# A four-layer transformer block on eight cores: the third layer's cross-attention from an unscaled query, the latent stage rebuilt, inverses by Ln and Exp

## The chip, the cores and the metric

One Trainium2 chip; the same program runs on 8 of its cores, each with one sequence of the batch (128 tokens of 128 features). The metric is the device time of a run in microseconds, taken on the slowest core. A profile is one execution on the chip, recorded by the hardware; times in it count from the start of the span of its core. Engines: PE is TensorE (PEld its weight loads), DVE is VectorE, ACT is ScalarE, POOL is GpSimd, SP is SyncE.

## What is computed

Four layers, each of an attention, a cross-attention to a context of 128 tokens and a feed-forward part, each with a layer norm before it and a sum behind it. All attentions have 16 heads of 8 features. Cut to what the change touches:

```
def layernorm(x): return (x - mean(x)) / sqrt(var(x) + 1e-5)
# layer 0, attention: queries, keys and values go to a latent of 32 per head
q, k, v = split(x @ c_attn_w.T + c_attn_b)
q_lat, k_lat, v_lat = (t @ w.T + b for each head)         # 8 -> 32
q_lat, k_lat = (t * cos + rotate_half(t) * sin)           # rope
att = softmax(causal((q_lat @ wqk_w.T + wqk_b) . k_lat * 32 ** -0.5))
y = (att . v_lat) @ l2o_w.T + l2o_b                       # 32 -> 8
out = y @ cproj_w.T + cproj_b
# layer 2, "attention": 128 steps of  h = tanh(xt + h @ Wh.T + bh)
# layer 2, cross-attention
q, k = layernorm(x) @ WQ.T, context @ WK.T
w = softmax(q . k / sqrt(128))                            # per head
out = exp((z_max + log(w . v')) / p) - shift) @ Wout.T
```

## The kernel before, in words

Everything is in SBUF; each core runs one straight program without loops on the chip. The Python functions make one stage each and append four programs (`vector`, `scalar`, `gpsimd`, `tensor`), which the block at the end (L1650 to L1680) runs one after the other on each engine. The order on an engine is the order of the code; between engines there are only waits on semaphores (`P.after`, `A.after`, `V.after`, `G.after` name a step of TensorE, ScalarE, VectorE, GpSimd). Stages by name: L0a, L0x, L0f, L1a, L1x, L1f, L2a, L2x, L2f, L3a, L3x, L3f (layer; a attention, x cross-attention, f feed-forward).

Weights are packed on the host into tensors of 128 rows (`COLUMNS`): C, L0, V0, X0, L1, X1, L2, L3, M2. SP issues one DMA each in this order (L1653 to L1661), x ahead of C and the context behind V0; the engines' programs wait on `loaded[...]`. All transfers are queued in the first 7 us.

`fill` (L224 to L227) issues matmuls of zeros, 512 columns each, whose results nobody reads; `FILLS` gives the number at each place. `fill_columns` (L229 to L233) does the same with 32 columns of weights and 320 of data.

`latent_stage` (L0a, from L591). `spread` (L602 to L608) lays the latent weights out by head, on VectorE for q, on GpSimd for k. TensorE: eight fills, normalise's turn (L239), fills `first`, q and k (L703, L704), fills `qk`, then for each of `q_lat`, `q_swap`, `k_lat`, `k_swap` four products with 128 rows (L716), with two small bias products between, the context's turn, the map with `wqk` (L731), the value parts (L733), four causal masks (L384), the joined value weights (L742), the scores by query on 32 rows each (L750), the value product (L755), four turned masks (L388), and then `by_key_tensor`: the scores once more, turned (L403), the shift by the row minimum (L414), sums (L421) and weighted values (L427). VectorE multiplies each rope bank by cos or sin (L631), adds q's two (L636), sums the bias, scales the map (L647), takes the minima (L464). GpSimd adds k's two (L690) and clears the value tables.

A by-key softmax: `by_query_tensor` (L394) makes scores with queries on the partitions, `by_key_lowest` reduces them to a minimum per row and head (L464), `split_lowest` (L448) writes it as two bfloat16 parts (on GpSimd for three groups of heads, on VectorE for the last), the shift subtracts it on TensorE in the turned scores, ScalarE takes Exp (L445). `by_key_result` (L468 to L473) takes the reciprocal of the summed bank on VectorE and multiplies.

`attention` (L777 to L885) is used for L0x, L1x, L2x, L3a, L3x: layer norm (`ln_vector`, `ln_scalar`, `ln_tensor`: statistics L197, L199, Ln and Exp for the inverse deviation L214, L216, normalise L203, turn L239, copy L208), query product L845, query scaled with bias into `qT` (L790, L792), scores, softmax, result. L2x ends with `gem_scalar` and `gem_vector` instead of `by_key_result`.

`recurrence` (L2a, from L1290): per step TensorE adds `wh` times the last state in four strips of 32 columns (L1353, 8 instructions), ScalarE takes Tanh (L1333), and two `fill_columns` follow. Behind the last step come the residual (L1365) and the states, turned (L1367), in one bank. VectorE meanwhile rounds the third layer's weights and prepares the experts' bias rows; it is idle from about step 99.

Of the kernel before, what the change touches and what calls it, by code (L numbers as in the profile page):

```python
# [25 lines left out]
H, HD = 16, 8  # L26
# [19 lines left out]
    "C": [("identity", 128), ("slot", SLOTS), ("head", H), ("less", 2), ("q_lat", LAT), ("q_swap", LAT), ("k_lat", LAT),  # L46
          ("k_swap", LAT)],
    "L0": [("wq", D), ("wk", D), ("q_b", 1), ("k_b", 1), ("q_lat_b", 1), ("q_swap_b", 1), ("k_lat_b", 1),
           ("k_swap_b", 1), ("v_b", 1), ("l2o_b", 1), ("cos", T), ("sin", T), ("l2o_all", 128)],
    "V0": [("causal", T), ("wqk", 128), ("wqk_b", 1), ("wv", D), ("l2o", ROUNDS * 128),  # L50
           ("cproj", D)],
# [8 lines left out]
    "L3": [("sq", D), ("sk", D), ("sv", D), ("so", D), ("sparse", T)] + CROSS +  # L60
# [8 lines left out]
FILLS = dict(start=8, first=8, qk=2, norm=7, mask=3, q=2, score0=0, score1=0, score2=0, turn0=0, turn1=0,  # L69
             weigh0=2, turn2=0, weigh1=0, turn3=2, step=2, experts=5, logits=1, memory=2, waves=6,  # L70
             keys=2, blend=10, ln=2, up=10, hidden=16, down=0, result=2, gem=3)
# [22 lines left out]
def build(nc, packs, rows_dram, x_dram, ctx_dram, out_dram, order):  # L94
    with ExitStack() as stack:
# [44 lines left out]
        keysT = {p: sb(f"keysT_{p}", [128, T]) for p in packs_with_context}  # L140
        probs, probsT = sb("probs", [128, ROUNDS, SLOTS, T]), sb("probsT", [128, ROUNDS, SLOTS, T])
# [249 lines left out]
        def by_query_tensor(pe, s, keys, filled):  # L391
            for g in range(ROUNDS):
                part = slice(LAT * g, LAT * g + LAT)
                pe.matmul(bank(g), qT[part], keys[part].rearrange("p j k -> p (j k)"), start=not filled, stop=True,  # L394
                          skip_group_check=True).then_inc(pe_done, P.step(f"{s}.scores{g}"))
# [61 lines left out]
        def by_key_gpsimd(pool, s):  # L457
            for g in range(ROUNDS - 1):
                split_lowest(pool, pool_done, G, s, g)

        def by_key_lowest(vec, s):
# [4 lines left out]
            split_lowest(vec, vec_done, V, s, ROUNDS - 1)  # L466
# [124 lines left out]
        def latent_stage():  # L591
            s, n = "L0a", new_stage()
            q_lat, k_lat, q_swap, k_swap, q_map = (scratch[:, j] for j in range(5))
            parts, joined, value_bias = scratch[:, 5], scratch[:, 6, 0:128], small[:, 4:5]
            v_heads, bias_parts, bias_heads = scratch[:, 12, 0:H], scratch[0:LAT, 12, 16:16 + H], scratch[:, 12, 32:32 + H]
            bias_sum = small[:, 5:6]
            qk = [scratch[:, 7, 0:128], scratch[:, 7, 128:256]]
            ropes = [("q_lat", q_lat), ("q_swap", q_swap), ("k_lat", k_lat), ("k_swap", k_swap)]
            by_head_weights = {name: scratch[:, 8 + i] for i, (name, _) in enumerate(ropes)}

            def spread(engine, done, steps, names):

                engine.wait_ge(loaded["C"], 16)
                for name in names:
# [74 lines left out]
            def gpsimd(pool):  # L679
                spread(pool, pool_done, G, ("k_lat", "k_swap"))  # L680
                for p in values:
                    last = pool.memset(values[p][:], 0.0)
# [1173 lines left out]
```

## Time and profile before

| | us |
|---|---|
| three runs | 222.14, 223.54 (median), 224.01 |
| the profiled execution | 223.06 |
| its spans, by core | 216.9 to 220.6 |
| first stage's last matmul starts, by core | 26.2 to 29.9 |
| recurrence, core 6 | 85.3 to 154.8 |

The span runs from a core's first instruction to its last. In a timeline a row is: start, duration, engine, line, operation, what is written from what, shapes, count of merged instructions, and in brackets the idle time before with what ended it. A chain is followed back from the last instruction, at each step to what released it or to the one before it on its engine.

### The profile page before, as it was taken

Reading aid. Unit: us, or ns where it says so; the run is one execution under the profiler, and the core shown is the slowest. Engines: PE = TensorE matmul, PEld = TensorE weight load, DVE = VectorE, ACT = ScalarE, POOL = GpSimd, SP = SyncE. Lnnn points to the kernel's source line nnn. Section 1 sums busy time; section 2 is a strip of 40 time slices with the busy share of each in tenths; the row PEclk is TensorE's granted clock in tenths of the full one; section 3 lists DMA queues with packets and bytes.
Section 4 is the critical chain, followed back from the end, with each engine's and each line's share of the span. In section 5 each row is a group of like instructions: output and inputs, shape, how many; then the busy total and the mean of one; then the engine's idle time right before and its main releaser. Section 6 shows DMA issues by size and latency. Waiting matters only on the chain.

```text
span 220.4 us, 5782 instructions; the slowest of 8 cores (216.9 to 220.6 us)
## 1 busy us (share of the span) xinstructions
PE 201.0 (91%) x2516; PEld 106.5 (48%) x2516; DVE 108.9 (49%) x289; ACT 80.7 (37%) x285; POOL 31.2 (14%) x70
## 2 busy tenths in 40 slices
PE   6599999999999898999999999999999998998983
PEld 1287766675547343333334333333474373844531
DVE  1756745453745671620430999000243863546554
ACT  3022443378414344333332333333445451317330
POOL 0812214906902000100000100000020000200000
PEclk9799999999999999999999999999999999999999
DMA  6999950000000000000000000000000000000000
GB/s 68 306 327 324 328 202 3 1 3 1 0 0 4 0 3 0 3 1 3 3 3 3 0 3 4 3 3 0 3 3 0 0 0 3 3 0 0 0 0 13
DMA packets 1759, 8.96 MB, mean 41 GB/s; under 512 B 195, under 2 KB 707, under 8 KB 1347
## 3 DMA queue, kind: packets, MB, share of 16 engines
q1 hardware_dynamic: 1734, 8.60, 13.1%
q8 instruction: 19, 0.31, 0.6%
q14 instruction: 6, 0.05, 0.1%
HBM read 8.54 MB, written 0.07 MB: 39 GB/s over the span
## 4 chain that ended last, share of the span: by engine, by line
PE 78%; DVE 11%; ACT 3%; issue 3%; DMA 2%; POOL 1%; SPq 0%; DVEq 0%; POOLq 0%
PE psum L233 16%; PE psum L1353 14%; PE psum L227 9%; PE psum L414 5%; PE psum L1584 3%; PE psum L421 2%; DMA weights_C<-in_C 2%; PE psum L394 2%; PE psum L427 2%; PE psum L716 2%; DVE normed L203 2%; PE psum L262 1%; PE psum L239 1%; PE psum L1594 1%; PE psum L845 1%
## 5 line engine op out<-in xcount | busy, mean ns | idle before, releaser
L233 PE MATMUL psum<-zeros 128*32 128x320 bf16 x254 | 54.9, 297 | 0.0
L227 PE MATMUL psum<-zeros 128*128 128x512 bf16 x157 | 42.0, 403 | 1.0 <-DVE zeros L614 1.0
L1353 PEld LDWEIGHTS psum<-scratch,weights_L 128*32 128x32 f32 x1016 | 20.0, 108 | 43.6 <-ACT scratch L1333 43.2
L1333 ACT ACTIVATE scratch<-psum 128x1 f32<-128x1 f32 x128 | 21.9, 171 | 48.0 <-PE psum L1353 47.4
L1353 PE MATMUL psum<-scratch,weights_L 128*32 128x1 f32 x1016 | 30.8, 181 | 2.0
L227 PEld LDWEIGHTS psum<-zeros 128*128 128x128 bf16 x157 | 15.3, 104 | 16.4 <-issue 3.4
L445 ACT ACTIVATE probs<-psum 128x512 f32<-128x512 f32 x20 | 10.9, 598 | 18.8 <-PE psum L414 18.8
L464 DVE TENSOR_REDUCE lowest<-psum 128x4 f32<-128x512 f32 x20 | 12.4, 683 | 6.8 <-PE psum L394 4.8
L233 PEld LDWEIGHTS psum<-zeros 128*32 128x32 bf16 x254 | 15.7, 96 | 0.0
L183 ACT ACT_TABLE_LOAD x12 | 15.4, 1283 | 0.9 <-PEq L1852 0.7
L197 DVE BATCH_NORM_STATS2 stats<-psum 128x6 f32<-128x128 f32 x10 | 3.0, 300 | 23.6 <-PE psum L1367 17.4
L452 POOL CAST lowest<-lowest 128x4 bf16<-128x4 f32 x15 | 2.8, 186 | 79.3 <-DVE lowest L464 78.1
L414 PE MATMUL psum<-minus,lowest 128*128 128x128 bf16 x160 | 10.8, 220 | 1.2 <-POOL lowest L454 1.2
L214 ACT ACTIVATE log_var<-moments,ln_eps 128x1 f32<-128x1 f32 x12 | 3.5, 294 | 22.0 <-DVE moments L199 21.6
L560 POOL TENSOR_TENSOR key_blocks_L<-keysT_L,weights_C 128x512 f32<-128x512 f32 x4 | 4.2, 1039 | 50.8 <-DVE keysT_L L547 30.0
L414 PEld LDWEIGHTS psum<-minus,lowest 128*128 128x128 bf16 x160 | 9.0, 98 | 2.9 <-POOL lowest L454 1.8
L421 PE MATMUL psum<-probs,sum_blocks 128*32 128x128 f32 x160 | 8.4, 276 | 0.0
L470 DVE RECIPROCAL inversesT<-psum 128x128 f32<-128x128 f32 x4 | 3.8, 958 | 8.9 <-PE psum L421 8.9
L1584 PE MATMUL psum<-weights_M,normedT_padded 128*128 128x512 f32 x16 | 7.6, 610 | 0.0
L239 PE MATMUL psum<-weights_C,normed 128*128 128x128 f32 x10 | 3.1, 309 | 4.3 <-DVE normed L203 4.1
L338 ACT ACTIVATE probs<-psum,lowest 128x128 f32<-128x128 f32 x16 | 5.6, 379 | 3.4 <-DVE lowest L352 3.4
L203 DVE TENSOR_SCALAR normed<-psum,moments,rstd 128x128 f32<-128x128 f32 x10 | 4.1, 409 | 5.2 <-ACT rstd L216 5.2
(391 smaller groups left out, 298.7 us busy)
## 6 DMA issues: line engine op xcount, KB each, us to landing
weights_L<-in_L SPq DMA_DIRECT2D x1, 2369.0 KB, 20.2
weights_M<-in_M SPq DMA_DIRECT2D x1, 2248.0 KB, 26.1
weights_X<-in_X SPq DMA_DIRECT2D x1, 1089.0 KB, 12.9
weights_L<-in_L SPq DMA_DIRECT2D x1, 613.0 KB, 10.1
weights_V<-in_V SPq DMA_DIRECT2D x1, 512.5 KB, 7.2
weights_X<-in_X SPq DMA_DIRECT2D x1, 463.0 KB, 8.8
weights_L<-in_L SPq DMA_DIRECT2D x1, 384.0 KB, 13.6
weights_L<-in_L SPq DMA_DIRECT2D x1, 324.0 KB, 5.8
```

The lines of the kernel that those rows point to most:

```text
L183: act.preload_act_table_set(name)
L203: vec.tensor_scalar(normed[:], source, moments[:, 0:1], rstd[:], ALU.subtract, ALU.mult).then_inc(vec_done, V.step(f"{s}.xn"))
L227: pe.matmul(target, zeros16[:], over_slots(zeros16[:])[:, 0:target.shape[-1] // T], start=True, stop=True)
L233: pe.matmul(psum[32 * j:32 * j + 32, n, 0:5 * 64], zeros16[:, 0:32], zeros16[:, 0:64].unsqueeze(1).broadcast_to([128, 5, 64]), start=True, ...
L338: last = act.activation(probs[:, g, j], score_bank(g, j), ACT.Exp, bias=lowest[:, h:h + 1], scale=-1.0, accum_out=sums[:, h:h + 1])
L414: last = pe.matmul(scores_of(g)[:, j], lowest16[:, part, h:h + 1].broadcast_to([128, T]), minus16[:], start=False, stop=part == 1, skip_gr ...
L421: last = pe.matmul(psum[LAT * j:LAT * j + LAT, 2, 0:128], sum_blocks[:, LAT * g:LAT * g + LAT], probs[:, g, j], start=first, stop=g == ROU ...
L445: act.activation(probs[:, g].rearrange("p j k -> p (j k)"), bank(TURNED[g]), ACT.Exp, scale=-1.0).then_inc(act_done, A.step(f"{s}.exp{g}"))
L464: vec.tensor_reduce(lowest[:, SLOTS * g:SLOTS * g + SLOTS], slots(bank(g)), AXIS_X, ALU.min).then_inc(vec_done, V.step(f"{s}.lowest{g}"))
L1333: act.activation(states[:, t:t + 1], bank(2)[:, t:t + 1], ACT.Tanh).then_inc(state_made, 1)
L1353: last = pe.matmul(psum[32 * j:32 * j + 32, 2, t:t + 1], W("L2", "wh", 32 * j, 32), states[:, t - 1:t], start=False, stop=True, skip_group ...
L1584: pe.matmul(hidden_bank(e), normedT, W("M2", "experts", e * 2 * EH, 2 * EH), start=False, stop=True).then_inc(pe_done, P.step(f"{s}.hidden ...
```

## The change

1. Packs: C shrinks to 134 columns; Q (264 columns: wq, wk, biases) and U (289: the k latent weights turned, l2o, wv, v bias) are new and are issued by ScalarE ahead of its first table load; R (512: rope weights by slot, zero-padded) is new; L0 keeps the tables `both`, cos, sin; V0 shrinks to 320 columns. SP's order is x, C, context, R, L0, V0, rows, then as before.
2. `latent_stage`: `spread` goes, the rope products run per group on 32 rows. q's two ropes come as halves of one layout (`both` holds cos and sin), so that no sum is needed and the map adds them. k's sum moves from GpSimd to VectorE. The value path becomes a product of weights (`mixed`, `joined`). The map's bias and the value bias go to ScalarE; TensorE makes the bias in 16 small instructions behind the softmax. Masks come ahead of the scores, the value product ahead of the map.
3. `by_key_inverses`: Ln and Exp with scale -1 on ScalarE in place of the reciprocal, for L0a, L0x, L1x and L3a.
4. L2x is `unscaled_attention`: the query is not normalised. `centred` is the centring matrix times the query weights, times -scale; the query of the residual and of 120 states is summed within the recurrence (`raw_query_step`, each in place of a step's fills), the last eight columns behind it. Minima of unscaled scores are multiplied by the inverse deviation in `split_lowest`; the turned scores use a query multiplied by the turned inverse deviation.
5. FILLS: start 8 to 9, first and qk gone, new lines 3 (was norm 7, in L0f), experts 5 to 4, result 2 to 1, new rstd 1 and scaled 1.

```diff
-        def split_lowest(engine, done, steps, s, g):
+        def split_lowest(engine, done, steps, s, g, scale=None):
             span = slice(SLOTS * g, SLOTS * g + SLOTS)
             engine.wait_ge(vec_done, V.after(f"{s}.lowest{g}"))
+            if scale is not None:
+                engine.wait_ge(act_done, A.after(f"{s}.rstd"))
+                engine.tensor_scalar(lowest[:, span], lowest[:, span], scale, None, ALU.mult).then_inc(
+                    done, steps.step(f"{s}.scaled{g}"))
+                engine.wait_ge(done, steps.after(f"{s}.scaled{g}"))
...
+        def by_key_inverses(act, s):
+            act.wait_ge(pe_done, P.after(f"{s}.summed"))
+            act.activation(log_sums[:], summed_bank, ACT.Ln).then_inc(act_done, A.step(f"{s}.log_sums"))
+            act.wait_ge(act_done, A.after(f"{s}.log_sums"))
+            act.activation(inversesT[:], log_sums[:], ACT.Exp, scale=-1.0).then_inc(act_done, A.step(f"{s}.inversesT"))
         def by_key_result(vec, s):
-            vec.wait_ge(pe_done, P.after(f"{s}.summed"))
-            vec.reciprocal(inversesT[:], summed_bank).then_inc(vec_done, V.step(f"{s}.inversesT"))
             vec.wait_ge(pe_done, P.after(f"{s}.weighed"))
-            vec.wait_ge(vec_done, V.after(f"{s}.inversesT"))
+            vec.wait_ge(act_done, A.after(f"{s}.inversesT"))
...
+            def rope(pe, name):
+                for g in range(ROUNDS):
+                    part = slice(LAT * g, LAT * g + LAT)
+                    last = pe.matmul(rope_banks(name)[:, g], W("R", name, part=part), qk[name[0] == "k"][part],
+                                     start=True, stop=True, skip_group_check=True)
...
+                pe.wait_ge(loaded["R"], 16)
+                pe.wait_ge(act_done, A.after(f"{s}.q"))
+                rope(pe, "q_first")
+                rope(pe, "q_second")
...
+        def raw_query_step(pe, s, t, states):
+            if t == 72:
+                pe.matmul(bank(0, 128), W("L3", "centre"), W("L2", "xq"), start=True, stop=True).then_inc(
+                    pe_done, P.step(f"{s}.centred"))
+            elif t == 80:
...
+            elif t == RAW_AT:
+                pe.matmul(raw_bank[:, 0:RAW_AT], centred[:], states[:, 0:RAW_AT], start=False, stop=True,
+                          skip_group_check=True).then_inc(pe_done, P.step(f"{s}.raw_first"))
...
+        def unscaled_attention(s, before, o, keys, table, key_ready, tail):
...
+                def query(vec):
+                    vec.wait_ge(pe_done, P.after(f"{s}.turn"))
+                    vec.tensor_tensor(qT[:], raw_qT[:], turn_bank, ALU.mult).then_inc(vec_done, V.step(f"{s}.q"))
+                by_key_lowest(vec, s, rstd_column, query)
...
+            def tensor(pe):
+                pe.wait_ge(vec_done, V.after(f"{s}.raw"))
+                key_ready(pe)
+                by_query_tensor(pe, s, keys, False, raw_qT)
+                fill(pe, bank(4), FILLS["rstd"])
+                pe.wait_ge(act_done, A.after(f"{s}.rstd"))
+                pe.transpose(turn_bank, rstd_wide[:], ident).then_inc(pe_done, P.step(f"{s}.turn"))
+                fill(pe, bank(4), FILLS["scaled"])
+                pe.wait_ge(vec_done, V.after(f"{s}.q"))
+                pe.wait_ge(act_done, A.after(f"{s}.residual"))
+                by_key_tensor(pe, s, lambda g, j: qT[LAT * g:LAT * g + LAT],
+                              lambda g, j: keys[LAT * g:LAT * g + LAT, j], table)
...
-                    fill_columns(pe, 6, 1, FILLS["step"])
+                    if not raw_query_step(pe, "L2x", t, states):
+                        fill_columns(pe, 6, 1, FILLS["step"])
...
-                pe.matmul(out_bank(n), ident, residual[:], start=True, stop=False)
+                pe.wait_ge(vec_done, V.after("L2x.raw_taken"))
                 pe.wait_ge(state_made, T)
+                pe.matmul(raw_bank[:, RAW_AT:T], centred[:], states[:, RAW_AT:T], start=False, stop=True,
+                          skip_group_check=True).then_inc(pe_done, P.step("L2x.raw_last"))
...
                 sync.dma_start(weights["C"][:], packs["C"]).then_inc(loaded["C"], 16)
+                sync.dma_start(context[:], ctx_dram).then_inc(loaded["ctx"], 16)
+                sync.dma_start(weights["R"][:], packs["R"]).then_inc(loaded["R"], 16)
                 sync.dma_start(weights["L0"][:], packs["L0"]).then_inc(loaded["L0"], 16)
                 sync.dma_start(weights["V0"][:], packs["V0"]).then_inc(loaded["V0"], 16)
-                sync.dma_start(context[:], ctx_dram).then_inc(loaded["ctx"], 16)
```

## Rows read from the trace of the kernel before

**Rows 1.** Spans of two of the eight cores and their mean granted TensorE clock.

```profile
core 0: 216.9 us, clock 0.999
core 6: 220.6 us, clock 1.000
```

**Rows 2.** Chain of waits, core 6, to 26 us: start us, us, engine, line.

```profile
6.80 3.41 PE psum L227 x8
14.67 1.98 PE psum L716 x16
20.35 1.10 PE psum L750 x32
21.87 0.86 PE psum L388 x4
23.83 1.89 PE psum L414 x32
```

**Rows 3.** Timelines of cores 6 and 0: the first stage's last matmul.

```profile
29.91 0.43 PE L771 MATMUL psum<-weights_V,resultT 128*128 128x128 f32 x2
...
26.24 0.42 PE L771 MATMUL psum<-weights_V,resultT 128*128 128x128 f32 x2
```

**Rows 4.** Core 6: one DMA issue; then issues with KB and us to landing.

```profile
2.08 0.43 SPq L1656 DMA_DIRECT2D weights_V<-in_V  x1
...
weights_M<-in_M SPq DMA_DIRECT2D x1, 2248.0 KB, 26.3
weights_V<-in_V SPq DMA_DIRECT2D x1, 512.5 KB, 7.0
```

**Rows 5.** DMA, core 6: 2 to 4 us; instruction queue, 24 to 26.

```profile
DMA packets 226, 0.20 MB, mean 99 GB/s; under 512 B 24, under 2 KB 215, under 8 KB 226
...
q8 instruction: 1, 0.02, 2.7%
```

**Rows 6.** Timeline of weight loads, core 0, 6.4 to 9 us.

```profile
6.54 1.53 PEld L227 LDWEIGHTS psum<-zeros 128*128 128x128 bf16 x8
8.18 0.41 PEld L703 LDWEIGHTS psum<-normedT_padded,weights_L 128*128 128x128 f32 x2
```

**Rows 7.** Timeline, core 6: VectorE in the first stage.

```profile
7.64 2.12 DVE L624 TENSOR_SCALAR scratch<-weights_C,weights_L 128x16 f32<-128x16 f32 x1
13.14 0.75 DVE L631 SCALAR_TENSOR_TENSOR scratch<-psum,weights_L 128x512 f32<-128x512 f32 x1 [1.68 <-PE psum L716]
15.18 0.69 DVE L636 TENSOR_TENSOR scratch<-scratch 128x512 f32<-128x512 f32 x1
```

**Rows 8.** Timeline, core 6: ends of two cross-attentions.

```profile
40.49 0.96 DVE L470 RECIPROCAL inversesT<-psum 128x128 f32<-128x128 f32 x1 [2.41 <-PE psum L421]
41.41 0.60 PE L227 MATMUL psum<-zeros 128*128 128x512 bf16 x2
...
165.19 0.28 ACT L1444 ACTIVATE log_sums<-psum 128x128 f32<-128x128 f32 x1 [1.07 <-PE psum L421]
```

**Rows 9.** Timeline, core 6: fills ahead of the hinge layer's turn.

```profile
43.18 1.69 PE L227 MATMUL psum<-zeros 128*128 128x512 bf16 x7
43.54 0.41 DVE L203 TENSOR_SCALAR normed<-psum,moments,rstd 128x128 f32<-128x128 f32 x1
```

**Rows 10.** Timeline, core 6: end of the recurrence, then the third cross-attention.

```profile
150.06 0.24 PE L1353 MATMUL psum<-scratch,weights_L 128*32 128x1 f32 x8
152.80 0.43 PE L233 MATMUL psum<-zeros 128*32 128x320 bf16 x2
154.81 1.28 ACT L183 ACT_TABLE_LOAD   x1
159.90 2.48 DVE L464 TENSOR_REDUCE lowest<-psum 128x4 f32<-128x512 f32 x4 [1.23 <-PE psum L394]
160.66 0.19 POOL L452 CAST lowest<-lowest 128x4 bf16<-128x4 f32 x1 [38.35 <-DVE lowest L464]
161.18 2.28 PE L414 MATMUL psum<-minus,lowest 128*128 128x128 bf16 x32 [0.38 <-POOL lowest L454]
```

More of the change, by code:

```diff
@@ L649, in vector @@
+                vec.wait_ge(vec_done, V.after(f"{s}.k_swap"))
+                vec.tensor_tensor(k_lat, k_lat, k_swap, ALU.add).then_inc(vec_done, V.step(f"{s}.k_turned"))
                 by_key_lowest(vec, s)
@@ L699, in tensor @@
                 ln_tensor(pe, s, 0)
[L700 to L701 removed]
+                pe.wait_ge(loaded["Q"], 16)
                 pe.wait_ge(vec_done, V.after(f"{s}.xnT"))
[L703 to L705 removed]
@@ L730, in tensor @@
-                pe.wait_ge(vec_done, V.after(f"{s}.q_turned"))
-                pe.matmul(bank(5), W("V0", "wqk"), q_lat, start=True, stop=True).then_inc(pe_done, P.step(f"{s}.map"))
-                for g in range(ROUNDS):
-                    last = pe.matmul(slots(bank(4))[:, g], slots(by_head_weights["k_lat"])[:, g], W("V0", "wv"), start=True,
-                                     stop=True)
-                last.then_inc(pe_done, P.step(f"{s}.parts"))
-                pe.wait_ge(act_done, A.after("masks"))
@@ L737, in tensor @@
-                pe.wait_ge(act_done, A.after("contextT"))
-                pe.wait_ge(vec_done, V.after(f"{s}.bias_heads"))
-                by_key_masks(pe, causal16, range(ROUNDS))
-                pe.wait_ge(act_done, A.after(f"{s}.parts"))
-                for r in range(ROUNDS):
-                    last = pe.matmul(joined_bank, slots(parts)[:, r], slots(W("V0", "l2o"))[:, r], start=r == 0,
-                                     stop=r == ROUNDS - 1)
-                last.then_inc(pe_done, P.step(f"{s}.joined"))
@@ new lines, in tensor @@
+                last.then_inc(pe_done, P.step(f"{s}.joined"))
+                pe.wait_ge(act_done, A.after(f"{s}.joined"))
+                pe.matmul(value_bank, normedT, joined, start=True, stop=True, skip_group_check=True).then_inc(
+                    pe_done, P.step(f"{s}.v"))
+                pe.wait_ge(loaded["V0"], 16)
+                pe.wait_ge(vec_done, V.after(f"{s}.q_second"))
+                for half, turned in enumerate((q_first, q_second)):
+                    last = pe.matmul(map_bank[64 * half:64 * half + 64], W("V0", "wqk"), turned, start=True, stop=True,
+                                     skip_group_check=True)
@@ L747, in tensor @@
+                last.then_inc(pe_done, P.step(f"{s}.map"))
+                pe.wait_ge(act_done, A.after("masks"))
+                by_key_masks(pe, causal16, (1, 2, 3))
+                pe.wait_ge(vec_done, V.after(f"{s}.k_swap"))
+                by_key_turned_masks(pe, causal16, range(ROUNDS))
+                pe.wait_ge(act_done, A.after(f"{s}.q_map"))
+                by_key_masks(pe, causal16, (0,))
+                pe.wait_ge(vec_done, V.after(f"{s}.k_turned"))
                 for j in range(SLOTS):
@@ L1292, in recurrence @@
             n = new_stage()
+            stage_of[s] = n
             states = scratch[:, 0, 0:T]
@@ L1717, in _swap, with _by_slot @@
     return w.reshape(LAT // 2, 2, -1)[:, ::-1].reshape(w.shape)
-def _by_head(w):
-    return np.tile(w.T, (H, 1))
+def _by_slot(w):
+    out = np.zeros((ROUNDS, SLOTS, HD, SLOTS, LAT), w.dtype)
+    for j in range(SLOTS):
+        out[:, j, :, j] = w.T
+    return out.reshape(128, 128)
 def lay_out(i):
```

322 lines of the change are left out of this document (182 added, 140 removed).

## The prediction

> **What bounds the kernel now.** I read the spans of the cores first, then the chain of waits from the left, then the timelines of the stretches that the diff touches, and last the DMA view. The profiled execution took 223.06 us; its slowest core, core 6, spans 220.6 us, so 2.5 us lie around the span, and I take them as fixed. It stands 0.2% under the 223.54 us median of the three runs. Core 0 spans 216.9 us [rows 1], 3.7 us less, and its first stage's last matmul starts 3.7 us earlier (26.24 against 29.91 us) [rows 3]: all that parts the cores happens in the first stage. After it the kernel is one chain without slack, and a microsecond saved on it is a microsecond saved.
>
> In the first stage (`latent_stage`) the chain is TensorE's own queue: eight fills until 10.21 us, the rope products (16 instructions of the last two names alone 1.98 us), the scores, the value product and the turned masks, the shifts [rows 2]. No weight arrives late there: the 512 KB pack V0 is issued at 2.08 us and lands 7.0 later, at 9.1 [rows 4]. Fills cost 0.43 us each on core 6 (3.41 for eight) [rows 2], which is 512 columns at the lower level, 1.2 GHz; on core 0 eight fit between 6.54 and 8.18 us [rows 6], 0.2 us each, the level of 2.4 GHz. Each came after a pause of some 2 us. So short pauses can leave TensorE at the lower level for a while, on some cores.
>
> **The first stage.** The change removes the eight fills ahead of q and the two behind k, VectorE's and GpSimd's spreading of the latent weights by head, the parts product and the bias chain on VectorE. The latent weights come ready by slot (pack R). A rope product becomes four pairs of instructions on 32 rows each. The nearest rows are the 32 score instructions of 32 rows, 1.10 us [rows 2], 0.034 each, so 8 per name cost 0.3 us and all four 1.1 us, where the old eight cost about 1.0 per name.
>
> With q free at about 7 us, the data becomes the limit. Up to the tables (pack L0) seven transfers of 128 rows are queued: x, C, ctx, R and L0 on SP, Q and U on ScalarE, 920 KB in 896 packets. By packets: in 2 to 4 us 226 small packets kept the engines busy [rows 5], so 16 engines pass 113 per us; 896 take 7.9 us from about 2 us, which is 9.9 us. By bytes: the old 1,040 KB up to V0 landed by 9.1 us, 7.1 us from 2 us on, 146 KB per us; 920 KB take 6.3 us, which is 8.3 us. I take 9.3 us and keep 8.3 to 9.9 for the range. Two DMA issues now stand ahead of ScalarE's table load: 0.43 us each, as on SP [rows 4]. The load of 1.28 us [rows 10] then ends by 3 us, when x itself has barely landed, so they cost nothing; if x came a microsecond sooner they would still not show, since C and Q are behind it. The ctx load moves ahead of R and L0 on SP's queue: its 128 packets are in the count. No row shows ScalarE's DMA queue. The Trainium skill, page "DMA: Bandwidth & Descriptors", section "Issuing engines are not separate DMA queues", says that transfers issued by different engines run on the same 16 engines and interleave, so a second issuing engine saves only issue time. By that rule the tables land as by my count of packets, nothing earlier, and the sum below would be 0.6 us longer; that a packet of another queue passes through a busy stretch at all is in the instruction queue's row [rows 5].
>
> From the tables on VectorE sets the pace: four rope instructions of 0.75 us and now also the key's sum of 0.69 [rows 7], which GpSimd did before: 9.3 + 3.0 + gaps of 0.2 = 12.5 us for the last rope. Behind it come four turned masks and one mask, 512 columns each, five times 0.21 us at 2.4 GHz or 0.43 at 1.2 [rows 2, 6], 1.1 or 2.1 us; the key's sum ends under them. The query's map, its bias on ScalarE and the other masks lie beside the key's ropes. Then the scores: 1.10 us [rows 2], or 2.2 at the lower level. TensorE is sparsely used from 5 to 12 us, so I take the middle of the two levels: 12.5 + 1.6 + 1.65 = 15.8 us for the end of the scores, against 21.45 [rows 2]: 5.7 us gained. With tables at 8.3 us and the full clock it is 13.7 us, 7.7 gained; with 9.9 us and 1.2 GHz 17.4, 4.0 gained.
>
> After the scores the value product and the turned masks (until 22.73, 1.28 us) are gone. The shifts ended at 25.72 [rows 2], 4.27 us after the scores. Now the fourth waits for four reductions, 2.48 us [rows 10], the split in two, 0.4, and runs 0.5: 3.4 us, 0.9 gained. At the end of the stage TensorE is already later than the inverse; the bias now costs 16 instructions of one column, by the eight of a recurrence step (0.24 us [rows 10]) 0.4 to 0.5 us: 0.4 lost, which also eats what the faster inverse would bring here. Sum of the stage: 5.7 + 0.9 - 0.4 = 6.2 us.
>
> VectorE's pauses go too: a TENSOR_SCALAR of 16 elements took 2.12 us [rows 7] while GpSimd cleared tables. The clearing now starts at once and could hold VectorE's own memsets by up to 0.5 us; x lands later than that, so I count nothing.
>
> **The inverse as Ln and Exp.** RECIPROCAL takes 0.96 us [rows 8] and the product waits for it. Two ScalarE instructions of 0.28 us [rows 8] and a hand-over of 0.1 take 0.66: 0.3 us sooner. In the two cross-attentions with a bias row TensorE arrives with its last fill, so one fill less (0.21 us) is what counts: 0.25 us each for L0x and L1x, 0.4 for L3a, where TensorE was early. ScalarE has nothing else to do there. Both functions are in the set already loaded. Together 0.9 us (bounds 0.4 to 1.2).
>
> **Other fills.** Seven fills end at 44.87 us though the normalised tile is ready at 43.95 [rows 9]; with three they end by 43.9, and 0.65 us goes until ScalarE's table load would be late next. One fill of five less ahead of the experts' turn: 0.2 us. Sum 0.85.
>
> **The third cross-attention.** Before: from the table load at 154.81 us, 1.28 us long, through statistics, normalising, turning, query product, scaling and scores to the shifts, 161.18 to 163.46 us [rows 10]: 8.65 us. Now the unscaled query is ready from the states, so the four score products (1.1 us) and the first reduction run under the table load, and the centre, the turned residual and 120 of 128 columns are done within the recurrence. What remains after the load: Ln 0.3, Exp over 128 columns 0.3, a turn 0.35, the product 0.35 on VectorE (157.5 us). VectorE waits for that turn with three reductions queued behind it, 0.62 each [rows 10], and its split, now of three small steps, 0.6: 160.0 us; the last shift 0.6 more: 160.7. GpSimd's split grows from two steps of 0.2 [rows 10] to three, 0.7 to 0.85 us a group, and could delay the third shift by 0.2: 160.9 us. Gain 2.6 us (bounds 1.8 to 3.0: from the shift taking its old 2.28 after the last key scores, to no GpSimd delay). The key scores, from 157.6 to 158.7, are inside.
>
> In the recurrence five steps carry a 128-column product instead of two fills of together 0.43 us [rows 10]; such a pair of instructions takes 0.43 too [rows 3]. I count 0, up to 0.3 lost. The waits added there, on VectorE's copies, have many steps of lead. The last eight columns add a short product ahead of the states' sum, 0.1 us, hidden by the table load.
>
> **Sum.** 6.2 + 0.9 + 0.85 + 2.6 = 10.5 us; 223.06 - 10.5 = 212.5. The slowest of eight cores counts, and a wait for code like that behind a slow core may come again, so I add 0.4: 212.9 us.
>
> **Rivals.**
> Early tables: two queues overlap the cost of a packet, tables at 8.3 us, TensorE soon at 2.4 GHz. For it: the rate by bytes. Against: the rate by packets. 2.0 us better: 210.9 us.
> Late and slow: tables at 9.9 us or after, and 1.2 GHz through masks, scores and into the shifts (the fills of core 6). The scores end at 17.4 us, and 32 shifts at half speed add up to 1.9 us more: 2.6 us worse on average, 215.5 us, at worst 216.5.
> The third layer gives nothing: the reductions and GpSimd's third step take the place of what is removed. Against it: reductions were there before, behind a later start. 2.6 us back: 215.5 us.
> Slower: ScalarE's queue is starved. SP queues everything at the start, and its last pack, M2, lands 26.3 us after its issue [rows 4]; if the engines served SP's ring first, Q and with it the first product would wait for some 30 us, where q began at 10: 20 us later, so 223.06 + 20 - 4.4 (the gains outside the stage) = 239 us. It decides against the change from a landing of Q after some 17 us on. Against it: an instruction packet came through in the middle of the load [rows 5]. The Trainium skill, page "DMA: Bandwidth & Descriptors", section "Queues, rings and completion order", says that an engine takes its rows in turn; by that rule, with which the instruction row agrees, this case is out.
>
> **How the numbers follow.** Forecast 0.50, early tables 0.15, late and slow 0.22, third layer 0.08, starved 0.02, and 0.03 for a mix that ends within 1% (about what a measurement of this kernel tells from no change). All but the last two are below 220.8 us: faster 0.95, same 0.03, slower 0.02. The range reaches from a little below the early case, 209.8, to the worst of the slow clock, 217.0.
>
> **What would show it.** Right: the scores of the first stage end at 15 to 17 us on the slowest core, chain on VectorE's ropes before them; `L0a.out` near 24 us; no RECIPROCAL of 128 columns; the shifts of L2x end some 6 us after the table load starts, and the recurrence's period is unchanged. Wrong: Q landing behind 8 us, fills or masks at 0.43 us beyond 16 us, a step of the recurrence longer than before, or VectorE idle between the reductions of L2x until long after the turn.

## The result, and the profile after

The changed kernel takes 215.88 us (median of four runs, 215.38 to 216.04) against 223.77 us: a ratio of 0.969, 95% interval 0.9656 to 0.9724. (Executions in which one die's cores show a lower clock are left out of the ratio, so it is not the quotient of these two medians.) A later series of seven runs of it gave a median of 215.84 us (213.75 to 216.35). The profiled execution took 215.98 us; its slowest core, core 7, spans 214.2 us. So 1.8 us lie around the span, where the prediction fixed 2.5.

The forecast was 212.9 us, 3.0 too low. A ledger by stage shows where that is. A stage is taken from the start of one layer's statistics on VectorE to the next one's, from core 6 before to core 7 after; the last column is a core after the change whose TensorE kept its clock in that stage (core 5).

| stage | before, core 6 | after, core 7 | gain | forecast gain | core 5 after |
|---|---|---|---|---|---|
| start to the end of L0a | 30.38 | 25.57 | 4.81 | 6.2 | 25.00 |
| L0x | 12.04 | 13.85 | -1.81 | 0.25 | 11.76 |
| L0f (hinge) | 6.72 | 6.08 | 0.64 | 0.65 | 6.08 |
| L1x | 11.62 | 11.30 | 0.32 | 0.25 | 11.29 |
| L2a (recurrence) | 73.40 | 73.92 | -0.52 | 0 | 73.91 |
| L2x | 11.68 | 9.19 | 2.49 | 2.6 | 9.19 |
| L2f (experts) | 15.07 | 14.86 | 0.21 | 0.2 | 14.86 |
| L3a | 12.51 | 12.17 | 0.34 | 0.4 | 12.17 |
| around the span | 2.5 | 1.8 | 0.7 | 0 | |

The other stages agree within 0.1 us. Everything behind L0x came as worked out, but for the recurrence. What was lost is in the first 39 us, up to the end of L0x, and it differs from core to core:

```profile
core 1: 211.5 us, clock 0.984
core 4: 212.8 us, clock 0.997
core 7: 214.2 us, clock 0.984
```

The next rows are the timeline of TensorE in core 1, then that of weight loads and of TensorE in core 7: start us, length us, instruction, count, and in brackets the idle time before it with what ended it. They answer to [rows 2, 3].

```profile
7.72 2.09 PE L699 MATMUL psum<-scratch,weights_R 32*128 32x128 f32 x32 [1.06 <-DMA weights_R<-in_R]
11.19 1.98 PE L736 MATMUL psum<-scratch,weights_V 128*64 128x512 f32 x4
15.54 1.17 PE L749 MATMUL psum<-scratch 32*128 32x128 f32 x32
```

```profile
19.62 0.22 PEld L423 LDWEIGHTS psum<-probs,sum_blocks 128*32 128x32 f32 x3
21.17 0.12 PEld L423 LDWEIGHTS psum<-probs,sum_blocks 128*32 128x32 f32 x3 [1.33 <-issue]
```

```profile
13.71 1.17 PE L749 MATMUL psum<-scratch 32*128 32x128 f32 x32
...
24.89 0.42 PE L773 MATMUL psum<-weights_V,resultT 128*128 128x128 f32 x1
...
26.61 3.17 PE L229 MATMUL psum<-zeros 128*128 128x512 bf16 x7
```

Core 1: the rope products take 2.09 us and the query's map 1.98 (on core 2 1.17 and 1.08), so TensorE runs at 1.2 GHz there, and the scores begin at 15.54 us. On core 7, where the map takes 1.08, they begin at 13.71; but in the middle of one group of weighing products TensorE stands still for 1.33 us with nothing to wait for that the program names ("issue"). Then it is at half clock: seven fills of L0x take 3.17 us, where they take 1.68 on core 5. The granted clock (the column ahead of the last two) in stretches of core 1, then of core 7:

```profile
8.00:13.00 5.00, 4.62 (x46) 2.74 (x46) 2.75 (x4) 0.73 (x3) 0.00 (x0) 0.50 0.98 299
15.00:20.00 5.00, 4.60 (x97) 3.65 (x96) 3.17 (x8) 1.33 (x3) 1.16 (x6) 1.00 1.07 363
```

```profile
20.00:22.00 2.00, 0.94 (x21) 0.63 (x19) 0.00 (x0) 0.34 (x2) 0.00 (x0) 1.00 1.00 331
22.00:24.00 2.00, 2.00 (x17) 1.56 (x16) 0.29 (x1) 0.51 (x2) 0.00 (x0) 0.82 0.99 314
24.00:30.00 6.00, 5.99 (x18) 3.27 (x18) 0.89 (x3) 2.53 (x9) 1.04 (x1) 0.50 0.93 318
```

So each core pays mainly in one of two places: a lower clock before the scores (cores 0, 1 and 3 to 6), or a wait for instructions with a lower clock behind it (cores 2 and 7). Core 0 pays for the first and falls to half clock in L0x as well, without that wait. The last column of the windows, GB/s, shows that the weights stream at some 300 or more through all of it. The kernel before has such a wait too, shorter, in core 6 (timeline of TensorE):

```profile
27.53 0.31 PE L421 MATMUL psum<-probs,sum_blocks 128*32 128x128 f32 x4 [0.70 <-issue]
```

VectorE's ropes in core 1 (two rows) and core 0, and landings in core 7 (KB, us from issue to landing; pack L0 is issued at 2.56 us), against [rows 4, 7]:

```profile
9.10 1.41 DVE L639 SCALAR_TENSOR_TENSOR scratch<-psum,weights_Q,weights_L 128x512 f32<-128x512 f32 x2 [2.25 <-PE psum L699]
11.66 1.41 DVE L639 SCALAR_TENSOR_TENSOR scratch<-psum,weights_Q,weights_L 128x512 f32<-128x512 f32 x2 [1.16 <-ACT values_self L669]
...
9.17 1.41 DVE L639 SCALAR_TENSOR_TENSOR scratch<-psum,weights_Q,weights_L 128x512 f32<-128x512 f32 x2 [1.79 <-DMA weights_L<-in_L]
```

```profile
weights_R<-in_R SPq DMA_DIRECT2D x1, 256.0 KB, 5.2
weights_L<-in_L SPq DMA_DIRECT2D x1, 192.0 KB, 5.4
```

On core 7 the tables land at 8.0 us, on the eight cores at 7.9 to 9.2. Only on core 0, at 9.2, does VectorE wait for them; elsewhere it waits for the rope products of TensorE, and then for ScalarE's copy of v. The data does set when those products begin: on seven cores TensorE waits 0.2 to 1.5 us for pack R (1.06 in the first row of core 1 above).

The third cross-attention in core 4, against [rows 10]:

```profile
149.80 1.28 ACT L185 ACT_TABLE_LOAD   x1
150.55 1.14 PE L396 MATMUL psum<-key_blocks_L,raw_qT 32*128 32x512 f32 x8
151.70 0.69 DVE L471 TENSOR_REDUCE lowest<-psum 128x4 f32<-128x512 f32 x1 [0.54 <-PE psum L396]
152.31 0.28 DVE L942 TENSOR_TENSOR qT<-raw_qT,psum 128x128 f32<-128x128 f32 x1
154.42 0.23 DVE L456 TENSOR_SCALAR lowest<-lowest,rstd_wide 128x4 f32<-128x4 f32 x1
155.04 1.07 PE L416 MATMUL psum<-minus,lowest 128*128 128x128 bf16 x16 [0.21 <-POOL lowest L461]
```

The scores start under the table load and end 0.6 us behind it, VectorE waits for the turn with three reductions behind it, and the last shift ends 6.3 us after the load began (forecast 6.1, before 8.65).

A step of the recurrence with one of the new 128-column products, and the step behind it, in core 4:

```profile
141.12 0.24 PE L1450 MATMUL psum<-scratch,weights_L 128*32 128x1 f32 x8
141.30 0.49 PE L906 MATMUL psum<-residualT,centred 128*128 128x128 f32 x2
141.43 0.17 ACT L1430 ACTIVATE scratch<-psum 128x1 f32<-128x1 f32 x1 [0.36 <-PE psum L1450]
141.71 0.24 PE L1450 MATMUL psum<-scratch,weights_L 128*32 128x1 f32 x8
142.02 0.17 ACT L1430 ACTIVATE scratch<-psum 128x1 f32<-128x1 f32 x1 [0.42 <-PE psum L1450]
```

From tanh to tanh it takes 0.59 us, where the others take 0.53: the extra pair ends at 141.79, and the next step's products begin at 141.71 instead of 141.66. That happens at steps 72, 80, 112, 116 and 120.

### The profile page after: what moved, and what is told of

The parts are those of the page before. It is cut to its first block, busy times and chain, and to the rows that moved or that the text cites. A ratio compares the mean times of both kernels' runs of the same rounds, so it can differ in the third digit from the quotient of the medians.

```text
span 214.2 us, 5757 instructions; the slowest of 8 cores (211.4 to 214.2 us)
## 1 busy us (share of the span) xinstructions
PE 196.3 (92%) x2498; PEld 103.8 (48%) x2498; DVE 99.3 (46%) x282; ACT 83.5 (39%) x295; POOL 28.2 (13%) x69
## 3 DMA queue, kind: packets, MB, share of 16 engines
q1 hardware_dynamic: 1878, 8.36, 12.3%
## 4 chain that ended last, share of the span: by engine, by line
PE 79%; DVE 11%; issue 4%; ACT 3%; POOL 2%; DVEq 0%; POOLq 0%
PE psum L235 16%; PE psum L1450 14%; PE psum L229 9%; PE psum L416 5%; PE psum L1684 3%; PE psum L423 3%; PE psum L396 2%; PE psum L429 2%; PE psum L264 1%; DVE lowest L471 1%; PE psum L241 1%; PE psum L1694 1%; PE psum L249 1%; PE psum L390 1%; PE psum L1668 1%
## 5 line engine op out<-in xcount | busy, mean ns | idle before, releaser
L235 PE MATMUL psum<-zeros 128*32 128x320 bf16 x244 | 52.7, 297 | 0.0
L229 PE MATMUL psum<-zeros 128*128 128x512 bf16 x133 | 36.9, 410 | 1.0 <-DVE zeros L621 1.0
L229 PEld LDWEIGHTS psum<-zeros 128*128 128x128 bf16 x133 | 13.2, 105 | 15.8 <-issue 4.9
L235 PEld LDWEIGHTS psum<-zeros 128*32 128x32 bf16 x244 | 15.1, 96 | 0.0
L423 PE MATMUL psum<-probs,sum_blocks 128*32 128x128 f32 x160 | 8.6, 276 | 1.1 <-issue 1.1
L216 ACT ACTIVATE log_var<-moments,ln_eps 128x1 f32<-128x1 f32 x11 | 3.2, 294 | 15.8 <-DVE moments L201 15.4
L486 DVE TENSOR_TENSOR resultT<-psum,inversesT 128x128 f32<-128x128 f32 x4 | 1.2, 292 | 12.3 <-ACT inversesT L481 12.3
L923 DVE COPY raw_qT<-psum 128x120 f32<-128x120 f32 x1 | 0.3, 281 | 13.1 <-PE psum L910 13.1
## 6 DMA issues: line engine op xcount, KB each, us to landing
weights_L<-in_L SPq DMA_DIRECT2D x1, 384.0 KB, 13.1
```

The source lines that it names most:

```text
L229: pe.matmul(target, zeros16[:], over_slots(zeros16[:])[:, 0:target.shape[-1] // T], start=True, stop=True)
L235: pe.matmul(psum[32 * j:32 * j + 32, n, 0:5 * 64], zeros16[:, 0:32], zeros16[:, 0:64].unsqueeze(1).broadcast_to([128, 5, 64]), start=True, ...
L423: last = pe.matmul(psum[LAT * j:LAT * j + LAT, 2, 0:128], sum_blocks[:, LAT * g:LAT * g + LAT], probs[:, g, j], start=first, stop=g == ROU ...
```

## The experiments

All were made from the changed kernel. The theory at the start, A, was: TensorE's clock in the opening, its wait for instructions under the weights' traffic, and the half clock behind that wait make up the loss.

**1. Holding back the weights (e1_gate).**

```diff
 for p in ("X0", "L1", "X1", "L2", "L3", "M2"):
+    if p == "L1":
+        sync.wait_ge(pe_done, P.after("L0a.weighed"))
     sync.dma_start(...)
```

> SyncE waits, behind pack X0, until the first stage's weighing is done before it queues packs L1, X1, L2, L3 and M2; all else as in the changed kernel. Theory A (on the cores that are early TensorE waits for its own instructions, which come through the same 16 DMA engines as the weights, and the pause then drops its clock): the wait of 1.06 to 1.48 us ahead of the sums (L423) on cores 2 and 7 goes, their L773 starts at 23.5 us instead of 24.1 to 24.9, the 13.85 us of L0x on them fall to 11.8, the slowest core is one with the low clock in the opening (span 212.8) and the time is 214.5 us. Rival B (the wait is the end of the code's own latency and has nothing to do with the weights' traffic): the wait stays, 215.9 us. Rival C (late packs): a stage before the recurrence waits for L1 or X1, slower than 216.5 us.

Measured: 221.55 us, ratio 0.9975 (0.9939 to 1.001): the whole gain gone. The wait of over 0.5 us at L423 is gone on all cores, as A expected. But on core 0 VectorE stood still (its timeline):

```profile
28.67 0.23 DVE L590 TENSOR_SCALAR scratch<-weights_L 128x128 f32<-128x128 f32 x1 [8.66 <-DMA weights_L<-in_L]
```

L590 is the first of the phases, whose weights are in pack L1, and VectorE computes them between the reductions and the first stage's result. Rival C held, in a place that no theory had named: the edit put the landing of L1, 6.0 us after its issue, on the path. L0x then took 13.5 to 14.4 us on all eight cores, so the half clock comes without a wait for code too, here behind a wait for the result (3.43 us on core 4).

**2. Fills in the opening (e2_fills).**

```diff
 ln_tensor(pe, s, 0)
+fill(pe, bank(3), 2)
...
 pe.transpose(context_bank, context[:], ident).then_inc(...)
+fill(pe, bank(3), 2)
```

> Two fills behind the first turn and two behind the turn of the context, where TensorE waits 0.48 and 0.5 to 1.1 us. Theory A: the granted clock stays at 1.00 from 7 to 15 us on nearly all cores, the scores (L749) start at 12.9 to 13.7 us there instead of 15.5 to 16.6, and then all meet the wait for instructions near 20.5 to 21.2 us, so L773 starts at 24.1 to 24.9 and L0x runs at half clock on more cores than before: 215.5 to 216.5 us, no gain. Rival D (the data and VectorE's ropes set the opening, the clock only follows): the scores move by less than 0.5 us, 215.9 us. If the clock alone were the cost: L773 at 22.0 to 22.5 us on all cores, 211.5 us.

Measured: 215.7 us, ratio 0.9704 (0.9659 to 0.9749), no gain. The scores start at 12.6 to 13.5 us on all eight cores, so the clock was the cost there, and rival D is out. Seven cores then meet the wait, of 1.03 to 2.17 us; five of those run L0x at half clock, 13.7 to 14.0 us, and their spans are 212.9 to 214.0. The three that escape the half clock span 209.8 to 210.3. The weight loads of core 7 in this kernel:

```profile
18.60 0.23 PEld L429 LDWEIGHTS psum<-probs,values_self 128*32 128x32 f32 x7
20.90 0.11 PEld L429 LDWEIGHTS psum<-probs,values_self 128*32 128x32 f32 x1 [2.07 <-issue]
```

In the changed kernel the wait stood behind the third L423 of the fourth group; here it is four pairs of instructions earlier, and four fills, of a weight load and a product each, were added ahead of it. The wait belongs to a place in the program's code, not to an operation. Nor does every wait bring the half clock: cores 0 and 6 waited 1.14 and 1.22 us and kept L0x at 11.7. The Trainium skill, page "Advanced Engine Details and Errata", section "ISA Cache", says that an engine takes its code in lines of 16 KB, 256 instructions; the trace agrees: the instruction queue moved 0.31 MB in 19 packets, 16.3 KB each. At 256 instructions each these make 4,864, an estimate by that page, and only TensorE's program is that long (4,996 recorded instructions).

**3. The value product first (e3_value_first).** The edit in short:

```diff
+joined            (behind the turn of the context)
 rope(pe, "q_first"); rope(pe, "q_second")
+v; pe.wait_ge(act_done, A.after(f"{s}.v"))
 rope(pe, "k_lat"); rope(pe, "k_swap")
-joined; v
```

> The products joined and v are moved ahead of the key's rope products, so that VectorE's key ropes no longer wait for ScalarE's copy of v (0.32 us on core 2, 1.16 us on core 1). Theory A: the key ropes of the cores at the low clock start at 10.8 us instead of 11.66, their scores 0.8 us sooner (14.7), those of cores 2 and 7 0.3 us sooner; the slowest cores are those that wait for instructions, so the time stays at 215.5 to 216.0 us. Rival D: VectorE's ropes are the limit of the whole stage on all cores, the time falls by 0.3 to 0.85 us, to 215.1 to 215.6 us.

Measured: 216.45 us (213.69 to 216.8), ratio 0.9761 (0.9718 to 0.9804), no gain. In the profiled execution, which was the fastest at 213.69, six cores start their scores at 12.6 to 13.1 us, with waits at L423 of at most 0.84, and three of them end at 208.9 to 209.0; the other three have L0x at 13.0 to 13.2 us, one of them without a wait. The two remaining cores are at the low clock, with scores at 15.7 to 15.8, no better than before: the 0.8 us expected there did not come, for at the low clock the key's rope products now wait for v in their turn, and VectorE's key ropes start at 11.56 us on core 3 (11.66 on core 1 of the changed kernel). Why the other executions took 216.2 us and more isn't shown, since they have no trace.

**4. All three (e5_all).** The edits of experiments 1 to 3, with three more fills between v and the key's ropes.

> All three edits together, with three more fills between v and the key's rope products. Theory A: scores start at 12.4 to 12.9 us on all cores, no wait for instructions, L773 at 21.5 to 22.3 us, no half clock in L0x: the slowest span is 209.0 to 209.8 us, the time 211.0 us (4.9 us under the changed kernel). Rivals B and D: 215 us or more, because the wait stays at 20.5 to 21.2 us or the scores do not move.

Measured: 218.91 us, ratio 0.9864 (0.9827 to 0.9901). The scores start at 12.6 to 13.4 us, no core waits at L423, and the wait for pack L1 spoils it as in experiment 1, again with L0x at 13.1 to 14.3 us on all cores.

**5. All three, pack L1 let through (e6_all_x1).**

```diff
-    if p == "L1":
+    if p == "X1":
```

> As the kernel with all three edits, but SyncE's wait stands behind pack L1: VectorE's phases, between the reductions and the first stage's result, read that pack, and had to wait for it. Theory A, mended (the clock in the opening, the wait for instructions under the weights' traffic, and the half clock that follows the wait are what was lost): scores at 12.6 to 13.4 us, no wait at L423 or L429, L773 at 21.5 to 22.5 us, spans 208.8 to 209.8 us on all cores, time 211.2 us. Rival E (the half clock after 22 us comes from the sparse end of the first stage itself, 16 one-column bias products and a wait for the result, and not from the wait for instructions): L0x takes 13.2 to 13.9 us on several cores though no wait is seen, slowest spans 210.5 to 211.5 us, time 212.8 us. Rival F (held-back packs make another stage late): over 213.5 us.

Measured: 212.1 us (211.77 to 212.6), ratio 0.9519 (0.9472 to 0.9566), 3.8 us under the changed kernel. Scores at 12.3 to 13.4, no wait, spans of seven cores 208.3 to 209.3. The eighth, core 4, spans 210.8: its L0x took 13.39 us at half clock without a wait. So two of A's mechanisms hold, the clock in the opening and the wait for code; what rival E expects, half clock without a wait, was seen beside them on one core, though its cause, the sparse end of the stage, is not shown. DMA of core 7 from 18 to 19 us in the changed kernel, and from 13 to 14 us here:

```profile
DMA packets 22, 0.37 MB, mean 373 GB/s; under 512 B 1, under 2 KB 1, under 8 KB 3
q8 instruction: 1, 0.02, 5.6%
```

```profile
DMA packets 1, 0.02 MB, mean 16 GB/s; under 512 B 0, under 2 KB 0, under 8 KB 0
q8 instruction: 1, 0.02, 8.4%
```

In either trace this is the first packet of code of the whole span. With the engines idle it starts 0.3 us after the scores (at 13.2 and 12.9 us); with the engines full of weights 5.0 us after them (at 18.7 and 13.7). TensorE goes on at 21.17 us, 1.6 us after that packet has moved. In every profiled execution the waits of 0.2 us or more at L423 and L429 end 1.2 to 1.6 us behind the first packet of code. So a late packet of code is what TensorE waits for.

**6. The gate alone (e7_gate_x1).** The edit of experiment 5 without the other two.

> The changed kernel with SyncE's wait for the end of the first weighing behind pack L1, and nothing else. Theory A: no wait of over 0.5 us at L423 or L429 on any core, L773 of the cores at full clock in the opening at 22.5 us instead of 24.1 to 24.9, those at half clock as before at 24.5 to 25.7, slowest span 212.8 us, time 214.5 us. Rival B (the wait has another cause): 215.9 us. Rival E: no wait, but L0x at half clock on the early cores, which are then at 211 to 212 us, time 214.5 us too; the stage times tell E from A.

Measured: 215.2 us (213.27 to 216.11), ratio 0.967 (0.9605 to 0.9735). In the profiled execution, 213.27 us, no core waits; cores 0 and 6, at the low clock in the opening, are the slowest with 211.5 and 211.3, and cores 1 and 3 take 13.1 to 13.3 us for L0x without a wait, as E says. The median does not confirm the 214.5 expected: inconclusive by itself.

**7. The inverse undone (e4_recip).** RECIPROCAL on VectorE in all four places.

> VectorE's RECIPROCAL put back in all four places of Ln and Exp (L0a, L0x, L1x, L3a), the fills as in the changed kernel. Theory: the undisturbed stage times go from 11.75 to 12.0 (L0x), 11.29 to 11.6 (L1x) and 12.17 to 12.5 us (L3a), 0.9 us together, the time from 215.9 to 216.8 us. Rival (only the smaller number of fills counted, the inverse is hidden behind TensorE): the stage times stay within 0.1 us, 215.9 us.

Measured: 217.1 us in two runs; L0x 12.04 to 12.10 on the undisturbed cores, L1x 11.63, L3a 12.51. The theory held by the stages: 0.33 + 0.34 + 0.34 = 1.0 us.

**8. The third layer undone (e8_third_old).**

> The third layer's cross-attention and the recurrence as in the kernel before, all else changed. Theory: L2x takes 11.68 us instead of 9.19, the recurrence from stage start to the next stage's statistics 73.40 instead of 73.85 to 74.04 (its five steps back at 0.53 us from 0.59, and the end 0.16 us shorter), so the time is 2.0 us longer, 217.9 us. Rival (the recurrence's 0.5 us come from something else, as the copies on VectorE): the recurrence stays at 73.9 and the time is 2.5 us longer, 218.4 us.

Measured: L2x 11.68, the recurrence 73.40 to 73.50, every one of the five steps back at 0.53 us: the theory held. It does not part the products from VectorE's copies, for this edit takes out both; experiment 11, which keeps the copies, does. Yet the time was 216.04 us in two runs, not 217.9: the profiled opening was better, with a wait of 0.81 us at most, and the latest core came to L0f at 37.1 us instead of 39.4. The changed kernel was therefore run again (e12_again):

> The changed kernel once more, without an edit, since with the old third cross-attention put back the time did not rise (216.0 us) though its stages were longer as expected: the first stage and L0x of its slowest cores were 2 us shorter than in the changed kernel. Theory P (the length of the first stage on the slowest core differs from execution to execution, by where TensorE's clock falls and by its wait for instructions, and is a property of no edit): the times spread over 213.5 to 216.1 us with a median below 215.4, and the profile has other cores with a wait at L423 or L429 than before. Rival Q (the place of the program's code decides, and the kernel with the old third layer had a better one): the times lie at 215.4 to 216.1 us again, the wait at L423 on the early cores is 1.3 to 1.5 us again.

Measured: 213.75 to 216.35 us, median 215.84. The profiled execution, 213.75 us, has waits at L423 on cores 2 and 3 alone, of 0.32 and 0.47 us, and its slowest cores are ones at the low clock in the opening. The same program thus spreads over 2.6 us, and between the two profiled executions of it all but 0.1 us of the difference between the slowest cores lies ahead of L0f. P's spread held, its median under 215.4 did not, and six of the seven times lie where rival Q has them, though the waits do not. So it stays open whether the better opening with the old third layer was chance; two runs of that kernel are too few, and the stages are what tells its worth.

**9. The bias early (e9_bias_early).** From e6_all_x1: the 16 one-column products into bank 0, between the scores and the shifts.

> As the kernel with all three edits and SyncE's wait behind pack L1, and the 16 one-column products of the first stage's bias stand between the scores and the shifts (TensorE waits 0.4 us there), in bank 0. Theory G (behind the weighing TensorE is the limit: the result is ready at 20.43 us and its product starts at 21.84, behind 1.2 us of bias products): the shifts end 0.5 to 0.6 us later, the weighing with them, the product of the result starts 0.6 to 0.7 us earlier, at 21.2 us, and with no sparse stretch ahead of it no core falls to half clock after 22 us: slowest span 208.6 us, time 210.7 us. Rival H (shifts and weighing are the limit, the bias is hidden behind the inverse): no gain or 0.5 us lost, 212.1 to 212.6 us.

Measured: 211.09 us, ratio 0.949 (0.9452 to 0.9527). Core 0, TensorE and VectorE, before this edit (first two rows) and with it:

```profile
20.14 0.29 DVE L486 TENSOR_TENSOR resultT<-psum,inversesT 128x128 f32<-128x128 f32 x1 [1.49 <-ACT inversesT L481]
...
21.95 0.39 PE L776 MATMUL psum<-weights_V,resultT 128*128 128x128 f32 x2
```

```profile
15.22 0.22 PE L766 MATMUL psum<-weights_Q,weights_U 128*32 128x1 f32 x2
...
16.42 1.96 PE L416 MATMUL psum<-minus,lowest 128*128 128x128 bf16 x32
...
21.58 0.39 PE L780 MATMUL psum<-weights_V,resultT 128*128 128x128 f32 x2
```

The result used to lie ready for 1.5 us. The bias is 1.2 us long (15.22 to 16.42); from the start of the scores to the result's product it is now 8.36 us (21.58 - 13.22) instead of 9.01 (21.95 - 12.94), a gain of 0.65, and no core of the profiled execution has L0x at half clock (11.70 to 11.83). G held for the gain. That the move is what keeps the clock up isn't shown: one core of eight fell before it, and in experiment 10, where the bias stands at its old place, none does (11.70 to 11.76).

**10. One queue (e10_one_queue).** From e6_all_x1: packs Q and U issued by SyncE.

> As the kernel with all three edits and SyncE's wait behind pack L1, but packs Q and U are issued by SyncE, between C and ctx. Theory J (two issuing engines save issue time alone): R and L0 are issued 0.86 us later and land as much later or less, the scores start 0.3 to 0.9 us later, time 212.4 to 213.0 us. Rival K (the second queue overlaps what a packet costs): L0 lands 1.5 us later or more, the scores 1.5 to 2 us later, 213.6 to 214.1 us.

Measured: 212.66 us in two runs; scores at 13.3 to 14.4 us, 0.7 later on the mean of the cores. Core 7 (Q and L0 issued at 1.62 and 3.50 us, in e6_all_x1 at 0.72 and 2.56):

```profile
weights_Q<-in_Q SPq DMA_DIRECT2D x1, 132.0 KB, 5.3
```

L0 lands 0.7 us later, as J says. The Trainium skill, page "DMA: Bandwidth & Descriptors", section "Issuing engines are not separate DMA queues", says that a second issuing engine saves issue time alone; for L0 the trace agrees, for Q it does not: issued 0.9 us later, Q lands at 6.9 us instead of 3.8, behind x and C of the same queue, and the first product waits 0.86 us for it. x gains: the first statistics start at 2.5 to 2.7 us instead of 3.0 to 3.8.

**11. Half the columns (e11_halves).** From e9_bias_early:

```diff
-if t == 72:     (128 columns of centre times the query weights)
+if t in (72, 73):     (64 columns each; the same at 80 and 81, and 60 to 64 at 120 and 121)
```

> As the kernel with the early bias, and three of the five 128-column products in the recurrence (at steps 72, 80 and 120) are cut into two of 64 columns (60 to 64) in neighbouring steps; those at 112 and 116 stay whole. Theory L (a step is longer where its extra product holds TensorE past the tanh): steps 72, 73, 80, 81, 120 and 121 take 0.53 us like the others, 112 and 116 stay at 0.59, the recurrence is 0.17 us shorter. Rival M (the loading of 128 columns of weights is the cost, not the columns that stream): all six stay at 0.59 us and the recurrence is 0.17 us longer. The time, 210.6 us or 210.9 us, can't tell them apart, the steps can.

Measured: steps 72, 73, 80, 81, 120 and 121 take 0.53 to 0.54 us, 112 and 116 still 0.59; the recurrence is 73.70 to 73.85. L held, with its own control in one trace; the stage is 0.12 us shorter on the mean of the cores, where 0.17 was expected. The time, 210.68 us, ratio 0.9455 (0.9423 to 0.9487), is the best of all, 5.2 us under the changed kernel; the interval doesn't part it from e9_bias_early.

## Why the prediction was right and where it was wrong

The sign and the range held; the forecast was 3.0 us low, and the time lies at the rival "late and slow" (215.5 us), of which only half came true: the clock was low on six cores, the tables were not late. That the measured time met this rival's number is luck: the slowest core paid for a wait and a half clock behind the scores, which the rival does not have. The other rival at 215.5 us, "the third layer gives nothing", is out (2.49 us). By its steps:

- **Third cross-attention, inverses, fills**: 2.49, 0.28 to 0.34 each, and 0.85 us, against 2.6, 0.9 in sum, and 0.85. Shown by the stages, the inverses and the third layer by experiments 7 and 8 too.
- **"The data becomes the limit", "from the tables on VectorE sets the pace"**: failed for the most part. The count by packets gave 9.9 us for the tables, the count by bytes 8.3, and 9.3 was taken; they land at 7.9 to 9.2, nearest to the bytes. The data did set the start of the ropes, by pack R. But what VectorE waited for then was TensorE, at 1.2 GHz through ropes, map and masks on six cores, and ScalarE's v; only core 0 waited for the tables. The forecast's end of the scores, 15.8 us, was met by no core: 14.0 and 14.9 us on cores 2 and 7, 16.6 to 17.9 on the others. Taking the middle of the two clock levels was the wrong choice where a core is wholly at one or the other: with four fills more the scores start at 12.6 to 13.5 us on every core (experiment 2).
- **The allowance of 0.4 us for "a wait for code"**: right mechanism, mis-sized and taken too narrowly. It was 0.70 us on core 6 before; now it is 1.3 to 1.5 us where TensorE is early (1.0 to 2.2 in experiment 2). The clock was low behind it on both cores, which costs 2.1 us more in L0x (13.85 against 11.76), a stage where only a gain was forecast. The half clock follows such a wait often, on seven of the nine cores with a wait over 1 us in the changed kernel and experiment 2, but comes without one too (experiments 1, 5 and 6), so the wait is not shown to be its only cause. This made a better opening worthless: whoever saved time in the opening came earlier to the wait (experiment 2), and the saving showed only with the weights held back as well (experiment 5).
- **The bias, 0.4 us**: mis-sized. The 16 instructions take 0.075 us each, not 0.03, so 1.2 us; 0.65 of it comes back when they move (experiment 9).
- **The recurrence, 0**: mis-sized, up to 0.3 was allowed. Five steps of 0.055 us make 0.28 (experiment 11 takes three of the five away, for 0.12 us); the short product ahead of the states' sum delays the statistics by 0.16 us (0.88 us behind the last tanh before, 1.04 after). That it is "hidden by the table load" holds for a third of it: Ln starts 1.40 us after the load began, where it was 1.29 before.
- **Time around the span**: 0.7 us less than fixed, in our favour, and no property of the change that a run here shows. Without this luck the forecast would have been 3.7 us low.
- **Its own signs of being wrong**: two of them came, fills at half clock beyond 16 us (seven in 3.17 us on core 7) and a longer step of the recurrence.

Open: why equal code falls to the lower clock on one core and not on its neighbour, and in one execution and not the next.

## What to carry to other kernels

A gain in an opening is worth what is left behind the next fixed point: here TensorE's own code, which arrives when the weights let it, and the low clock that was often seen behind the wait. Work that is needed late should be queued late, but look for every early reader of a pack before it is held back. Where a unit has two speeds, forecast both outcomes for the slowest core and not their mean.

## What the runs showed of the hardware

- TensorE can stand still for up to 2.2 us in the middle of a group of products, for one 16 KB packet of its own code, while the weights move at over 300 GB/s: the packet starts 5.0 us after the scores on core 7, and 0.3 us after them with the weights held back, where no core waits.
- The granted clock in the rows can be wrong early in an execution: on core 4 it reads 1.00 throughout, while the map takes 1.98 us there as on core 1, where it reads 0.50. The Trainium skill, page "TensorE: Matmul & The Clock Gate", section "Seeing it yourself", warns that these clock records can't always be trusted; this trace agrees, and the length of a known instruction is the better witness.
- A step with 128 streamed columns behind its own products runs 0.055 us long; with 64, and the same 128 columns of weights to load, not at all.
